# Second layer: a raw-weight buffer of its own for the fifth expert, loaded when attention ends

**Profiler page.** One profiled execution on the slowest core, in us unless ns is written; L12 is line 12 of the kernel. 1 busy time (PEld: TensorE's weight loads), 2 busy tenths in 40 slices (PEclk: granted clock), 3 DMA queues, 4 the chain that ended last, 5 costly groups with the idle time before them and its releaser, 6 DMA issues.

```text
span 447.3 us, 7881 instructions; the slowest of 8 cores (438.1 to 447.3 us)
## 1 busy us (share of the span) xinstructions
PE 399.1 (89%) x2871; PEld 313.2 (70%) x2871; DVE 310.0 (69%) x713; ACT 226.0 (51%) x367; POOL 109.0 (24%) x123
## 2 busy tenths in 40 slices
PE   4869999999999799999996899997979965999994
PEld 4659898898898696677684656564545554786862
DVE  3794667565673868897727386798989894477646
ACT  2864555555553555256554346436368252475720
POOL 0032234334237020000010033243355212042100
PEclk9997999999999999999999699999999998799998
DMA  7947675775774544726313622122830544999122
GB/s 202 320 158 213 190 226 154 235 236 152 224 255 115 206 150 141 236 56 177 74 46 95 200 63 52 37 68 70 301 136 1 176 201 92 207 319 312 78 91 77
DMA packets 23026, 70.94 MB, mean 159 GB/s; under 512 B 4861, under 2 KB 7421, under 8 KB 20418
## 3 DMA queue, kind: packets, MB, share of 16 engines
q1 hardware_dynamic: 18770, 58.65, 42.2%
q0 software_dynamic: 4208, 11.68, 8.9%
HBM read 53.91 MB, written 9.44 MB: 142 GB/s over the span
## 4 chain that ended last, share of the span: by engine, by line
PE 66%; DVE 12%; DMA 11%; issue 4%; ACT 4%; SPq 2%; POOL 0%; DVEq 0%; POOLq 0%; ACTq 0%
PE ps L1898 29%; PE ps L2086 8%; DMA rows<-h_rows,token_row 8%; PE ps L2301 5%; PE ps L2273 4%; PE ps L2142 4%; PE ps L2016 3%; PE ps L2313 2%; DVE block_max L1747 2%; PE ps L2281 2%; PE ps L1909 2%; DMA pair<-y_rows 2%; SPq L627 1%; PE ps L2378 1%; PE ps L2111 1%
## 5 line engine op out<-in xcount | busy, mean ns | idle before, releaser
L1294 DVE TENSOR_TENSOR gu_lo<-gu_raw,gu_hi 128x704 fp32r<-128x704 f32 (+1 forms) x67 | 55.9, 862 | 28.2 <-ACT gu_hi L957 17.5
L836 POOL DMA_INDIRECT rows<-h_rows,token_row x31 | 35.2, 1136 | 89.6 <-DVE result_row L1446 53.7
L1747 DVE TENSOR_REDUCE block_max<-ps 128x4 f32<-128x512 f32 x64 | 42.2, 686 | 17.6 <-PE ps L2273 17.3
L957 ACT ACTIVATE gu_hi<-gu_raw 128x704 fp32r<-128x704 f32 (+1 forms) x68 | 49.6, 755 | 2.4 <-issue 2.4
L1256 ACT ACTIVATE pair<-ps 128x1024 f32<-128x1024 f32 x32 | 32.7, 1022 | 21.5 <-PE ps L2313 21.1
L938 POOL TENSOR_TENSOR x_sb<-x_sb,block_weight 128x256 f32<-128x256 f32 x27 | 20.6, 762 | 77.6 <-DVE block_weight L1790 77.0
L846 POOL DMA_INDIRECT y_rows<-y_sb,result_row x20 | 20.7, 1033 | 67.5 <-ACT y_sb L1060 65.1
L2086 PE MATMUL ps<-dn_hi,actsT 128*128 128x512 f32 (+3 forms) x102 | 35.8, 408 | 0.0
L2273 PE MATMUL ps<-kst,qst 96*128 96x512 f32 x64 | 28.5, 470 | 7.0 <-DVE block_max L1747 4.9
L1898 PE MATMUL ps<-rowsT_hi,gu_hi 128*128 128x288 f32 (+1 forms) x192 | 34.4, 301 | 0.0
L1898 PE MATMUL ps<-rowsT_hi,gu_lo 128*128 128x288 f32 (+1 forms) x192 | 33.2, 295 | 0.0
(11 more groups left out here) (221 smaller groups left out, 894.8 us busy)
## 6 DMA issues: line engine op xcount, KB each, us to landing
gu_raw<-w_gu SPq DMA_DIRECT2D x14, 1408.0 KB
dn_raw<-w_dn SPq DMA_DIRECT2D x12, 768.0 KB, 8.8
pair<-y_rows SPq DMA_DIRECT2D x10, 512.0 KB, 4.7
kst<-kT_hi SPq DMA_DIRECT2D x62, 64.0 KB, 2.0
gu_raw<-w_attn SPq DMA_DIRECT2D x3, 1024.0 KB
dn_more<-w_dn SPq DMA_DIRECT2D x4, 768.0 KB, 14.3
x_sb<-w_gu SPq DMA_DIRECT2D x2, 1408.0 KB, 11.3
x_sb<-x SPq DMA_DIRECT2D x4, 512.0 KB, 7.8
```

What stands on the lines that cost most here:

```text
L836: nc.gpsimd.indirect_dma_start(out=rows[0:rows_of_block, slot, :], out_offset=None, in_=h_rows, in_offset=bass.IndirectOffsetOnAxis(ap=tok ...
L957: nc.scalar.activation(gu_hi[:, j % 2, cols], gu_raw[place][:, cols], ACT.Copy).then_inc(gu_hi_done, 1)
L1294: v.tensor_tensor(gu_lo[:, j % 2, cols], gu_raw[raw_place(j)[0]][:, cols], gu_hi[:, j % 2, cols].bitcast(F32), ALU.subtract).then_inc(gu_l ...
L1747: v.tensor_reduce(block_max[:, q, half * HALF_BLOCKS:(half + 1) * HALF_BLOCKS, h], bank.rearrange("p (j k) -> p j k", k=P), AX.X, ALU.max) ...
```

**Timings so far.**

| what | value |
|---|---|
| time, median of 3 runs | 450.75 us (448.66 to 451.97) |
| the profiled execution's own time | 449.28 us |
| its span, slowest core (core 4) | 447.3 us |
| spans of cores 0 to 3 | 439.5, 441.5, 440.9, 441.0 us |
| spans of cores 4 to 7 | 447.3, 438.1, 446.0, 447.2 us |
| TensorE busy | 399.1 us (89%) |

**Reference program.**

```python
x = x + 0.5 * ffn(layernorm(x))     # x (2, 1024, 512)
x = x + attn(layernorm(x))          # 16 heads of 32, softmax over 1024 keys
x = x + 0.5 * ffn(layernorm(x))

def ffn(h):                          # 8 experts, inner size 352, top 2 of softmax(router)
    for e in range(8):
        gate, up = split(h @ gate_up[e].T)
        y = silu(gate) * up @ down[e].T
        out += combine[:, e] * y
```

**Modification.**

`h_sb` (4 tiles of `h`) and `pair` (results read back; during attention its memory holds the probabilities) become two views of one tensor, `h_pair`. A fifth raw buffer of 2816 columns lies in it from column 1024 on, over the last two tiles of `h_sb` and most of `pair`. In the second layer expert 4 uses it. Its load is issued once the last probabilities have been used, ahead of the load of down weights 3 and of the stores of `h`. Experts 5, 6 and 7 then use the buffers of experts 1, 2 and 3, where 4, 5, 6 and 7 used those of 1, 2, 3 and 4. Before the pairs of the second layer are read back, the queue waits for the split of expert 4.

```diff
-    SWEPT, SWEPT_RAW, HELD, THIRD = 0, 1, 2, 3
+    SWEPT, SWEPT_RAW, HELD, THIRD, FOURTH = 0, 1, 2, 3, 4
-    GU_PLACES = (0, 0, 1, THIRD, 0, 1, THIRD, 0)
+    GU_PLACES = (0, 0, 1, THIRD, FOURTH, 0, 1, THIRD)
...
-        h_sb = sb(ctx, "h_sb", [P, 4, D])
+        h_pair = sb(ctx, "h_pair", [P, (4 + 2 * CHOSEN) * D])
+        h_sb = h_pair[:, 0:4 * D].rearrange("p (t d) -> p t d", d=D)
...
-        pair = sb(ctx, "pair", [P, 2, CHOSEN, D])
+        pair = h_pair[:, 4 * D:].rearrange("p (a b d) -> p a b d", a=2, b=CHOSEN)
...
-            gu_raw += [h_more[:].rearrange("p t d -> p (t d)"), x_sb[:, QT:TT, :].rearrange("p t d -> p (t d)")[:, 0:GU_COLS]]
+            gu_raw += [h_more[:].rearrange("p t d -> p (t d)"), x_sb[:, QT:TT, :].rearrange("p t d -> p (t d)")[:, 0:GU_COLS],
+                       h_pair[:, QT * D:QT * D + GU_COLS]]
...
             sp.wait_ge(outT_ready, GROUPS)
             load_gu(GU_BASE[1] + 3)
+            sp.wait_ge(probs_used, STEPS)
+            load_gu(GU_BASE[1] + 4)
             sp.wait_ge(unit_full, NUMBER["O", QT - 1])
             load_dn(DN_BASE[1] + 3)
             store_h(1)
-            load_gu(GU_BASE[1] + 4)
             load_dn(DN_BASE[1] + 4)
             load_dn(DN_BASE[1] + 5)
             run_blocks(sp, 1, lambda plain: None, start(1), lambda i, before: None, sweep(1))
+            wait_gu_split(sp, GU_BASE[1] + 4)
             load_pairs(1)
```

More of the change, by code:

```diff
@@ L136, in macaron_block @@
     RAW_ROUTED = (True, True)
-    HT_BY_DVE = ((), ())
     LN_GROUP = TT // 2
@@ L406, in macaron_block @@
         h_out = [sem(f"h_out{n}") for n in range(4)]
-        gu_in, dn_in = [sem(f"gu_in{n}") for n in range(4)], [sem(f"dn_in{n}") for n in range(6)]
+        gu_in, dn_in = [sem(f"gu_in{n}") for n in range(5)], [sem(f"dn_in{n}") for n in range(6)]
         rows_in = [sem(f"rows_in{n}") for n in range(3)]
@@ L415, in macaron_block @@
         kept_lo = sem("kept_lo")
-        stack_in = [sem(f"stack_in{n}") for n in range(GROUPS)]
+        stack_in = [sem(f"stack_in{n}") for n in range(2)]
         stack_late, stack_by_pool = [[sem(f"stack_late{n}_{h}") for h in range(HG)] for n in range(2)], sem("stack_by_pool")
@@ L424, in macaron_block @@
         rows_hi, silu_done, acts_hi, y_copied = sem("rows_hi"), sem("silu_done"), sem("acts_hi"), sem("y_copied")
-        hT_copied, hT_copied_dve, logitsT_copied = sem("hT_copied"), sem("hT_copied_dve"), sem("logitsT_copied")
+        hT_copied, logitsT_copied = sem("hT_copied"), sem("logitsT_copied")
         unit_hi, query_hi, values_copied = sem("unit_hi"), sem("query_hi"), sem("values_copied")
@@ L459, in wait_hT @@
         def wait_hT(engine, m, t):
[L461 to L466, removed]
+            engine.wait_ge(hT_copied, (0, TT)[m] + t + 1)
         def hT_buffer_free(engine, m, t):
@@ L632, in wait_stacked @@
                 if not half:
-                    engine.wait_ge(stack_in[g], 16 * 3 * HG)
+                    engine.wait_ge(stack_in[g % 2], 16 * 3 * HG * (1 + g // 2))
                 elif (g, h) == BY_POOL:
@@ L771, in stack_keys @@
                 for h in range(HG - (g == 0 and half)):
-                    stack_head(sp, g, h, stack_late[g % 2][h] if half else stack_in[g], slice(half * BANK, (half + 1) * BANK))
+                    stack_head(sp, g, h, stack_late[g % 2][h] if half else stack_in[g % 2], slice(half * BANK, (half + 1) * BANK))
             def stack_queries(n):
@@ L1300, in logitsT_of @@
                 v.tensor_copy(logitsT[:, n * PER * P:(n + 1) * PER * P], ps[:, ROUTE_BANK + n % 2, 0:PER * P]).then_inc(logitsT_copied, 1)
[L1302 to L1306, removed]
             def split_dn(j, chunks):
```

**Effect.** Slower: a run takes 0.65% more time than it did.

The changed kernel takes 453.0 us (median of 31 runs, 449.38 to 465.96) against 449.86 us for the kernel before in the same measurement: ratio 1.0065, 95% interval 1.0045 to 1.0085. It is slower, by about 3 us. (In some executions of either kernel the cores of one die ran at a lower clock for the whole run; ratios and differences of spans leave those out, the medians of times here do not.)

A forecast was written before the change was run, and what follows sets the result against it. TensorE was taken to set the second layer's pace except at late gathers, the slowest core the time. Core 7's gain of at most 1 us, less perhaps half for stores, was summed to 1 us: 449.5 us, 8 in 10 between 445.5 and 454.

The forecast's parts named there:

- the queues have room: Second layer: expert 4's 1.4 MB load moves from 375 us to 354 us, two down loads to about 362 us, into free queues.
- The collision becomes smaller: Gathers at 375 us meet only expert 5's load, half the bytes; core 4's 6.2 us of waits shrink 2 to 3 us.
- Perhaps half a microsecond is lost: Stores of h, behind 1408 KB more, land about 4.5 us later, near the gathers' start at 370.37 us; perhaps 0.5 us lost.
- The sum: Core 7, waiting 1.3 us for gathers, gains at most 1 us; stores lose perhaps half; net gain for slowest core 1 us.
- The clock after a wait: TensorE on core 4 after gather waits: gate/up products take 3.52 us, later 1.99 us; up to 1.5 us to be saved.
- The slowest core sets the time, so little is won: Core 4 gains some 3 to 4 us, but core 7, only 0.1 us shorter, can hardly gain more than 1 us.
- The rival named last: Stores land some 4 us after gathers could begin; TensorE stalls on every core, clock down: 455.5 us; slower by over 1%: 0.18.

**Why the prediction was wrong.**

The kernel was forecast about 1 us faster, at 449.5 us, and came out about 3 us slower, at 453.0 us: inside the stated range of 445.5 to 454 us, but the other way. (Ratios here are of a kernel's time to that of the kernel before, with the 95% interval; that of the changed kernel is 1.0065, 1.0045 to 1.0085.)

- **Main cause.** The change puts two blocks of weights into the 16 us between the end of attention and the first gather: expert 4's 1.4 MB, and, by the order of the queue, the 1.5 MB of down weights 4 and 5 that had waited behind it. From the load of expert 3 on, the DMA engines then have 5.8 MB to move and have moved 5.25 MB when the gathers start, still at 381 GB/s where they had been idle (3 GB/s). The stores of `h` land late (8.9 us after their issue in the mean of the cores, against 4.2), the first gather starts 1.2 us later in the mean and its rows take 1.2 us longer, and on the worst cores TensorE waits 9 to 12 us for rows where it had waited 5 to 6. Runs on one chip bear it out: the changed kernel 1.0054 (1.0021 to 1.0087); the old order with only the down loads early 0.9996 (0.9962 to 1.003); with expert 4's load behind the stores and the down loads held 0.9992 (0.9955 to 1.0028).
- **The step that failed: "the queues have room" at 354 us.** The forecast moved expert 4's load from 375 us, in the middle of the gathers, to the end of attention, as if the DMA queues were free there. They have room for either block and not for both. The prediction counted half the bytes at 375 us and called the collision smaller; it never added up what the stretch from 354 to 370 us would have to carry. 2.8 MB plus 3.0 MB in 16.4 us is some 350 GB/s, and the changed kernel managed 5.25 MB in 17.7 us. Each block alone fits: the old order with an unused 1.4 MB load ahead of the stores gave 1.0000 (0.9963 to 1.0038), and with only the down loads early 0.9996.
- **"The collision becomes smaller": not so.** From the first gather to 28 us after expert 3's load the DMA moved 2.03 MB against 1.81 MB before. Before, the gathers had a start in an empty queue, 4.3 to 4.5 us ahead of the next loads on every core. In the changed kernel they begin under the rest of the down loads, and on core 4 only 2.5 us ahead of expert 5's load (375.61 against 378.12 us). The two profiles of the changed kernel have 16 cores. On six of them this head start was 1.5 to 2.5 us; there TensorE waited 9.1 to 12.5 us for rows and took 95.0 to 99.9 us from expert 3's load to the end. On the other ten it was 3.9 to 4.5 us; they waited 0.5 to 5.1 us and took 87.9 to 92.4 us, where the kernel before took 88.6 to 94.0 us. In these profiles the loss is that of the six. The 3 to 4 us that the forecast took off core 4 did not come; it waited 9.1 us for rows, not 6.2 us.
- **"Perhaps half a microsecond is lost" to the late stores: the delay right, its cost mis-sized.** The 1.4 MB were reckoned as 4.5 us of delay, at 319 GB/s; the stores landed 4.7 us later in the mean of the cores (8.9 less 4.2), and 5.9 us later on core 4 (10.0 less 4.1). But a mean hides what the slowest core meets: they landed after 6.8 to 10.6 us, and where it was 10 us or more the first gather started 18.2 to 18.8 us after expert 3's load, not 16.4, and on three of those four cores it lost its head start as told above. The down loads behind the stores seem to have a part in it: with the same 1.4 MB ahead of the stores and no down loads right behind them, the stores never took more than 9.8 us (16 cores of two kernels), with them 10 us or more on seven of 16. Why, no run shows.
- **The sum.** At most 1 us gained by core 7 less half a microsecond for the stores is half a microsecond at most, not the 1 us that was taken, and 449.5 us is 1.25 us under the 450.75 us then measured. It is a small slip beside the 3 us.
- **The clock after a wait, of which up to 1.5 us was to be saved: right in kind, not saved.** After core 4's waits one set of gate/up products took 3.02 us and a later set 1.91 us, where before it had been 3.52 and 1.99 us: that cost was there already. On core 3 it is worse than before. Busy time by engine, granted clock (before the last two columns), DMA share and GB/s in three stretches of the changed kernel, core 3:

```profile
364.00:374.00 10.00, 4.67 (x39) 4.15 (x37) 3.52 (x14) 2.65 (x5) 3.38 (x3) 0.96 0.92 294
374.00:384.00 10.00, 2.95 (x11) 2.95 (x12) 2.10 (x6) 1.80 (x3) 0.94 (x1) 0.50 0.58 133
384.00:394.00 10.00, 10.00 (x51) 8.30 (x51) 5.47 (x12) 5.09 (x10) 1.02 (x1) 0.86 0.06 9
```

and of the kernel before, whose core 3 reached this point within 0.1 us of the same time:

```profile
364.00:374.00 10.00, 6.08 (x48) 5.50 (x47) 5.35 (x22) 2.65 (x5) 3.56 (x4) 0.95 0.51 91
374.00:384.00 10.00, 10.00 (x52) 8.37 (x51) 5.64 (x11) 5.79 (x10) 0.55 (x2) 0.88 0.95 238
384.00:394.00 10.00, 10.00 (x60) 8.34 (x59) 7.53 (x15) 7.19 (x14) 5.00 (x4) 1.00 0.97 275
```

  From 374 to 384 us TensorE was busy 2.95 us of the ten instead of all ten, at a granted clock of 0.50 (1.2 GHz), and in the next ten the clock was 0.86 where it had been 1.00. From expert 3's load to its end core 3 took 98.8 us against 92.9 us.
- **"The slowest core sets the time, so little is won": right, and it works both ways.** In the changed kernel's profile the mean of the cores from expert 3's load to the end is 92.9 us against 92.1 us, the longest 98.8 against 94.0 us. The loss sits on some cores, three of eight in each profile, and the time is that of the slowest.
- **The rival named last** (stores landing after the gathers could begin, a stall and a slow clock behind it, 455.5 us) had the direction and half of the mechanism. The stall did not come on every core, as it said, but on three of eight, and it left out the gathers' own slowing.

The Trainium skill, "DMA: Bandwidth & Descriptors", section "Queues, rings and completion order", says that on each DMA engine the descriptors of one issuing queue are consumed in ring order, and that an engine with work in several queues takes turns between them. The traces agree with the first half: the stores, issued behind 1.4 MB more, landed 8.1 and 7.9 us after their issue in the two kernels without down loads right behind them, and not 4.2. The ring order alone doesn't account for the 10 us and more on some cores once the down loads stand behind the stores. They agree with the second as far as they show it: gathers from GpSimd's queue got through while SyncE's loads were in flight, only slower (6.4 us against 4.7 us to the first block with expert 4's load behind the stores).

What stays open: how the loss divides between late stores and slow gathers. With expert 4's load behind the stores, so that these are on time, and 5.8 MB issued, the mean core was 1.5 us slower, every core kept its head start of 4.3 to 4.5 us and none waited more than 7.1 us; the time was 1.0012 (0.9977 to 1.0047), which allows no loss and most of it. With the load ahead of the stores and only the down loads held it was 1.0013 (0.9975 to 1.0051), with a highest wait of 6.9 us. So the long waits of the six cores were seen only with both blocks and late stores together; that these waits are the whole loss is read from two profiles and no run tests it alone.

**What to carry to other kernels.**

Before a load is moved to where a queue "has room", add up all bytes issued from there to the next transfer that something waits for, with everything that stood behind the moved load in program order, and divide by the rate that the trace shows; it was the load together with its followers that overfilled this stretch. Look at the spread of the cores and not only at their mean: here the stores were 4.7 us later in the mean, as reckoned, and three cores of eight set the time. A wait in a queue can be useful: here it kept both blocks together out of the way of stores and gathers of 256 KB each. A small transfer on the critical path is safest ahead of bulk loads, if those have slack; here the best mean core (1.5 us less) came with the stores ahead of both blocks and the down loads right behind them, and expert 4's load last, at its old time.

**What the runs showed of the hardware.**

- With eight cores loading weights, one core's DMA engines moved 5.25 MB in 17.7 us in the mean of the cores (297 GB/s), with up to 433 GB/s in slices full of weights on core 4. In the eight slices after them, in which the gathers run, it was 46 to 177 GB/s at busy shares of 0.2 to 0.9: one slice of share 0.9 moved 144 GB/s. A busy share near one says little of the bytes.
- Two kernels with the same order of work (the kernel before, and its layout changed alone) differ by 1.6 us in the mean wait for gathers of one profile, and one and the same kernel (the one before) took 451.4 us in the first set of experiments and 449.3 us in the second, 0.5% (medians of the runs that the ratios compare). To see an effect smaller than that, both kernels have to run side by side; the cores' mean span, with a standard error of 0.2 to 0.3 us, told more than the slowest core's time.
